# A decoder's six layers on one core: GpSimd's side work after the normalisations, a mask added by a product, and another order of the last stage's first part

## The chip, the cores and the metric

One core of one Trainium2 chip. The metric is the time of one execution on the device in microseconds. The core has five engines that each run their own list of instructions in order and wait for each other through semaphores: TensorE (PE, products and transposes, results to PSUM), VectorE (DVE), ScalarE (ACT), GpSimd (POOL) and SyncE (SP), which here issues transfers.

## The reference

The input `x` is (16, 256, 128), the context (16, 64, 96), all in float32. Six residual layers follow each other, each closed by a layer normalisation:

```python
x = _layernorm(x + _L0_attn_ref(...))    # linear attention with decay
x = _layernorm(x + _L0_xattn_ref(...))   # cross-attention, 8 heads, out @ Wo + bo
x = _layernorm(x + _L0_ffn_ref(...))     # 8 experts, top 2, gated slot attention
x = _layernorm(x + _L1_attn_ref(...))    # one head, identity masked
x = _layernorm(x + _L1_xattn_ref(...))   # cross-attention on layer-normalised inputs
x = _layernorm(x + _L1_ffn_ref(...))     # 16 heads plus 8 experts, top 2
```

The fourth layer is what the mask is for:

```python
attn = jnp.einsum('blh,bmh->blm', q / hidden, k)
attn = jnp.where(eye[None, :, :], mask_value, attn)   # -finfo.max on the diagonal
attn = jax.nn.softmax(attn, axis=-1)
return jnp.einsum('blm,bmh->blh', attn, v)
```

## The kernel before, in words

The 16 sequences are done in two rounds of 8; a round is 4 items of 2 sequences, an item is 4 tiles of 128 tokens. `xs` holds the normalised rows, `zs` what a layer adds up before its normalisation. All orders are written out by hand: in each round every engine runs `linear_attention`, `cross_attention` (c = 0), `experts`, `self_attention`, `cross_attention` (c = 1), `heads_and_experts`, and hands over by counting semaphores (`S["name"].at(now, n)` is "n in this round").

The normalisation (`normalise_item`, L1634) is four `tensor_scalar` instructions of VectorE of 128x128 for each item, from `zs` to `xs`, both in SBUF. In the first cross-attention all four items are normalised in a row. In the second, one item is normalised, and then each item's second normalisation (L1729, the product of `xs` and `again`) alternates with the next item's first. At its end, two items are normalised before the last item's sum is added up, two after it. VectorE then builds block-masked keys `x_K` (L1735).

GpSimd has three small jobs in a round beside the experts: `cross_attention` spreads the values over heads (`x_V`, L2212) as soon as ScalarE has kept them (`x_v`); `add_row` (L2219) writes `zs = xs + row`, a bias row, for each item as soon as it is normalised (`bo` after layer 1, `m_bv` after layer 5) or once the self-attention's values are kept (`s_bv`); `sum_of_experts` clears the spare columns of `m_V` (L2306, L2307) and later adds two sums. The values product L644 needs `x_V`. In the last stage the maxima (L2104) overwrite `xs`, so the first waits for the first `m_bv` row.

The self-attention: TensorE makes values (L505), then for each item the scores in PSUM (L962, four products of 256 columns). VectorE adds `no_self` (a mask of 128x512, L2065) into SBUF and takes the negated maxima of the rows (L2068); ScalarE takes the exponentials with sums (L1500); TensorE transposes them (L972).

The last stage begins on TensorE with transposes, queries (L992) and keys (L997) of item 0, then products from which VectorE takes row maxima (`first_maxima`, L1112), the logits of all tokens (L1022, 16 products of 8 columns), and more maxima, queries and keys. VectorE ranks the experts from the logits (`ranks`, L1781 to L1798, 4.8 us in a row), and keeps keys (`keep_keys`, L2086). ScalarE keeps queries and spreads quads of heads (`quad_of`, L1530, L1531). TensorE's list there:

```python
                first_maxima(now, 0)
                pe.wait_ge(*S["xT_kept"].at(now, 5 * ITEMS + 4))
                ...
                mm.then_inc(*S["logits"].up(now))
                first_maxima(now, 1)
                pe.wait_ge(*S["q_kept"].at(now, ITEMS + 1))
                queries(now, 1, 1)
                pe.wait_ge(*S["m_k_kept"].at(now, 1))
                keys(now, 1, 2)
                first_maxima(now, 2)
```

Of the kernel before, what the change touches and what calls it, by code (L numbers as in the profile page):

```python
# [17 lines left out]
P = 128  # L18
B, T, D = 16, 256, 128
# [51 lines left out]
           ("no_self", HALF * T)]  # L71
# [3 lines left out]
def _places(widths):  # L75
# [26 lines left out]
    4, "m_QK": 16, "m_max_scores": 64, "m_max_read": 64, "m_k_kept": 4, "m_v_made": 4, "m_mxT": 16, "m_v_kept":  # L102
# [71 lines left out]
def build(nc, x, ctx_tok, ctx_T, w_pack, w_ctx, col_pack, ctx_cols, const_pack, b_experts, out):  # L174
    ctx = ExitStack()
    with ctx:
# [93 lines left out]
        def XY(it):  # L270

            return PS[:, 2 * it:2 * it + 2, :]
# [222 lines left out]
        def _(pe):  # L495
# [449 lines left out]
            def self_attention(now):  # L945
# [12 lines left out]
                for it in items:  # L958
                    pe.wait_ge(*S["v_kept"].at(now, ITEMS + it + 1))
                    for t in tiles:  # L960
                        b = t // HALF
                        mm = pe.matmul(XY(it)[:, b, t % HALF * T:(t % HALF + 1) * T],  # L962
                                       lhsT=s_qT[it][:, t * P:(t + 1) * P], rhs=s_kT[it][:, b * T:(b + 1) * T],
                                       start=True, stop=True)
                    mm.then_inc(*S["s_scores"].up(now))
# [42 lines left out]
            def heads_and_experts(now):  # L1008
# [8 lines left out]
                first_maxima(now, 0)  # L1017
                pe.wait_ge(*S["xT_kept"].at(now, 5 * ITEMS + 4))
# [6 lines left out]
                first_maxima(now, 1)  # L1025
                pe.wait_ge(*S["q_kept"].at(now, ITEMS + 1))
                queries(now, 1, 1)
                pe.wait_ge(*S["m_k_kept"].at(now, 1))
                keys(now, 1, 2)
# [175 lines left out]
        def _(act):  # L1205
# [281 lines left out]
            def self_attention(now):  # L1487
# [9 lines left out]
                for it in items:  # L1497
                    act.wait_ge(*S["s_max"].at(now, it + 1))
                    for t in tiles:
                        e = act.activation(s_S[it][:, t], s_S[it][:, t], ACT.Exp, bias=s_mx[it][:, t:t + 1],  # L1500
                                           accum_out=s_sum[it][:, t:t + 1])
                    e.then_inc(*S["s_exp"].up(now))
# [55 lines left out]
            def heads_and_experts(now):  # L1558
# [5 lines left out]
                keep_in(now, 3)  # L1564
                quad_of(now, 0, 1)
                keep_queries(now, 1, 1)
# [43 lines left out]
        def _(v):  # L1610
# [436 lines left out]
            def self_attention(now):  # L2047
# [15 lines left out]
                for it in items:  # L2063
                    v.wait_ge(*S["s_scores"].at(now, it + 1))
                    v.tensor_tensor(s_S[it].rearrange("p (b t) n -> p b (t n)", b=IB), XY(it), over(K("no_self"), 1, IB),  # L2065
                                    ALU.add).then_inc(*own.next())
                    v.wait_ge(*own.all())
                    v.tensor_reduce(s_mx[it], s_S[it], AX.X, ALU.max, negate=True).then_inc(*S["s_max"].up(now))  # L2068
# [80 lines left out]
            def heads_and_experts(now):  # L2149
                keep_keys(now, 0, 2)  # L2150
                maxima(now, 0)
                maxima(now, 1)
                maxima(now, 2)
                maxima(now, 3)
                keep_keys(now, 1, 2)
# [49 lines left out]
        def _(pool):  # L2205
# [3 lines left out]
            def cross_attention(now, c):  # L2209
                for it in items:  # L2210
                    pool.wait_ge(*S["x_v"].at(now, c * ITEMS + it + 1))
                    pool.tensor_tensor(x_V[it], x_kv[it][:, D:].rearrange("p (b d) -> p b d", d=D),  # L2212
                                       over(K("v_heads"), 1, IB), ALU.mult).then_inc(*S["x_V"].up(now))
# [98 lines left out]
            for r in range(ROUNDS):  # L2312
                now = Now(r)
                cross_attention(now, 0)
                add_row(now, "bo", "x_made", 0)
                experts(now)
                add_row(now, "s_bv", "v_kept", ITEMS)
                cross_attention(now, 1)
                add_row(now, "m_bv", "x_made", 4 * ITEMS)
                sum_of_experts(now)  # L2320
# [82 lines left out]
```

## Time and profile before

| | |
|---|---|
| median of 3 runs | 1608.88 us (1608.01 to 1609.45) |
| the profiled execution | 1607.09 us, of which the span 1605.0 us |
| instructions | 30915 |
| busy in the span | TensorE 84%, VectorE 77%, ScalarE 58%, GpSimd 19% |
| granted TensorE clock, mean | 0.925 of full |
| share of the last chain | TensorE 65%, VectorE 27%, ScalarE 4% |

The page gives each engine's busy time, the chain of work that ended last (followed back from the last instruction to whatever released it) and the costliest groups by line. The chain can be listed in order of time; the timeline lists an engine's instructions with their idle time before them in brackets and what ended it; windows give busy time and granted clock of a stretch. Times in rows are in microseconds from the span's start. A float32 product shows as two records in the trace. The two rounds begin at 0 and near 790 us.

### The profile page before, as it was taken

What the parts mean: (1) busy time and instruction counts of PE and PEld (TensorE: products, weight loads), DVE (VectorE), ACT (ScalarE), POOL (GpSimd) and SP (SyncE); (2) the same over time, 40 slices, a digit from 0 to 9 for tenths busy, and PEclk for the clock granted to TensorE, in tenths of its full rate; (3) what the DMA queues carried; (4) which work ended last, traced back from release to release, by engine and by line L of the source; (5) the groups of instructions that cost most, each with busy time, mean ns of one, the idle gap of its engine ahead of it and who ended that gap; (6) DMA issues with size and microseconds to landing.
All of it is one profiled execution on the core that took longest, in us unless ns stands there. A gap on an engine that the chain in (4) does not pass through costs nothing.

```text
span 1605.0 us, 30915 instructions
## 1 busy us (share of the span) xinstructions
PE 1350.3 (84%) x12368; PEld 973.3 (61%) x12368; DVE 1241.8 (77%) x2497; ACT 923.6 (58%) x1831; POOL 302.3 (19%) x261
## 2 busy tenths in 40 slices
PE   4487799999987787989966869999999788689886
PEld 2466677777765654545445657777777566445443
DVE  0787799999876766777668769999998768667775
ACT  3553677777754554654463636777777456356543
POOL 0020453242431010000001014432424210100000
PEclk9777999999999887999986869999999998889999
DMA  9910111110100000000000001110110000000000
GB/s 303 284 29 1 40 57 36 36 44 28 31 24 1 11 1 1 2 1 1 2 26 1 1 10 50 44 47 28 42 30 26 19 1 1 1 1 2 1 1 27
DMA packets 79069, 51.89 MB, mean 32 GB/s; under 512 B 5968, under 2 KB 76521, under 8 KB 78672
## 3 DMA queue, kind: packets, MB, share of 16 engines
q1 hardware_dynamic: 74832, 41.81, 8.8%
q0 software_dynamic: 4096, 8.11, 1.7%
q8 instruction: 99, 1.62, 0.4%
q14 instruction: 42, 0.34, 0.1%
HBM read 19.19 MB, written 31.00 MB: 31 GB/s over the span
## 4 chain that ended last, share of the span: by engine, by line
PE 65%; DVE 27%; ACT 4%; issue 3%; SPq 1%; DMA 0%; DVEq 0%; ACTq 0%
PE PS L1123 8%; PE PS L853 8%; DVE arena L1956 5%; DVE xs L2104 4%; PE PS L1165 4%; PE PS L812 3%; PE PS L796 3%; PE PS L840 3%; DVE xs L1634 3%; PE PS L861 2%; PE PS L633 2%; PE PS L892 2%; DVE stats L1616 2%; PE PS L869 2%; PE PS L505 2%
## 5 line engine op out<-in xcount | busy, mean ns | idle before, releaser
L1555 ACT ACTIVATE arena<-PS 128x512 f32<-128x512 f32 x256 | 138.6, 594 | 146.9 <-PE PS L1123 146.9
L2104 DVE TENSOR_REDUCE xs<-PS 128x4 f32<-128x1024 f32 x128 | 156.0, 1224 | 71.3 <-PE PS L1112 71.3
L1123 PE MATMUL PS<-arena 32*128 32x256 f32 x1024 | 144.9, 402 | 27.4 <-DVE xs L2104 25.6
L1112 PE MATMUL PS<-arena 32*128 32x256 f32 x1024 | 144.0, 422 | 12.6 <-DVE xs L2104 9.7
L1123 PEld LDWEIGHTS PS<-arena 32*128 32x128 f32 x1024 | 92.6, 186 | 87.0 <-issue 82.3
L2268 POOL TENSOR_SCALAR arena<-arena 128x512 f32<-128x512 f32 x56 | 83.2, 1486 | 323.8 <-ACT arena L1410 323.8
L853 PE MATMUL PS<-arena 128*128 128x128 f32 (+1 forms) x1024 | 127.9, 278 | 12.7 <-DVE arena L1956 12.7
L853 PEld LDWEIGHTS PS<-arena 128*128 128x128 f32 x1024 | 119.1, 191 | 25.0 <-DVE arena L1956 24.8
L1956 DVE TENSOR_TENSOR arena<-PS,consts 128x1024 f32<-128x1024 f32 x64 | 78.4, 1224 | 42.8 <-PE PS L840 42.8
L1414 ACT ACTIVATE arena<-arena 128x512 f32<-128x512 f32 x64 | 40.3, 630 | 111.5 <-POOL arena L2268 89.9
L1112 PEld LDWEIGHTS PS<-arena 32*128 32x128 f32 x1024 | 86.9, 196 | 18.6 <-issue 14.3
L2227 POOL DMA_INDIRECT sent<-arena,row_no x64 | 65.5, 1023 | 155.1 <-DVE row_w L1917 68.3
L2310 POOL TENSOR_TENSOR arena<-arena 128x512 f32<-128x512 f32 x8 | 12.5, 1559 | 406.7 <-DVE arena L2130 406.7
L1963 DVE SCALAR_TENSOR_TENSOR arena<-PS,consts 128x1024 f32<-128x1024 f32 x64 | 77.7, 1215 | 2.9 <-PE PS L881 2.9
L2237 POOL DMA_INDIRECT arena<-made,row_no x64 | 72.7, 1136 | 34.5 <-issue 18.8
L2130 DVE SCALAR_TENSOR_TENSOR arena<-PS,r_w,arena 128x128 f32<-128x128 f32 x224 | 66.0, 343 | 14.4 <-PE PS L1184 14.4
L881 PE MATMUL PS<-arena 64*128 64x128 f32 x1024 | 74.4, 285 | 1.1
L1184 PE MATMUL PS<-weights,arena 128*128 128x512 f32 x128 | 72.0, 645 | 1.3 <-DVE zs L2138 1.3
L812 PE MATMUL PS<-arena,consts 128*128 128x512 f32 x128 | 69.0, 621 | 4.4 <-DVE arena L1932 4.4
L505 PE MATMUL PS<-weights,arena 128*128 128x128 f32 x384 | 53.8, 290 | 21.7 <-DVE arena L1839 12.5
L881 PEld LDWEIGHTS PS<-arena 64*128 64x128 f32 x1024 | 62.1, 187 | 15.3 <-ACT arena L1448 13.3
L505 PEld LDWEIGHTS PS<-weights,arena 128*128 128x128 f32 x384 | 48.4, 200 | 35.1 <-DVE arena L1839 15.7
(268 smaller groups left out, 3496.7 us busy)
## 6 DMA issues: line engine op xcount, KB each, us to landing
sent<-zero SPq DMA_DIRECT2D x8, 1024.0 KB, 10.3
made<-zero SPq DMA_DIRECT2D x8, 1024.0 KB, 10.2
made<-arena SPq DMA_DIRECT2D x60, 128.0 KB, 1.8
arena<-sent SPq DMA_DIRECT2D x52, 128.0 KB, 2.1
weights<-w_pack SPq DMA_DIRECT2D x1, 3592.0 KB, 11.5
x_in<-x SPq DMA_DIRECT2D x8, 256.0 KB, 5.9
out<-xs SPq DMA_DIRECT2D x8, 256.0 KB, 2.4
consts<-const_pack SPq DMA_DIRECT2D x1, 1317.0 KB, 13.4
```

The source lines that it names most:

```text
L505: mm = pe.matmul(dst[:, t * P:(t + 1) * P], lhsT=lhs[:, t * P:(t + 1) * P], rhs=w, start=True, stop=True)
L812: pe.matmul(bank(j, 3), lhsT=K("mid_sum"), rhs=g_sp[j][:, 1], start=True, stop=True).then_inc(*S["g_decay"].up(now))
L853: mm = pe.matmul(bank(j, 0)[:, at:end], lhsT=g_A[j][:, h, b], rhs=g_s[j][:, at:end], start=True, stop=True)
L881: mm = pe.matmul(bank(j, h % 2)[:, at:at + CAP], lhsT=g_sT[j][lanes, b, h // 2], rhs=g_qT[j][lanes, b, h // 2], start=True, stop=True)
L1112: mm = pe.matmul(max_banks(2 * m + part)[:, h % 2, t * T:(t + 1) * T], lhsT=m_Q[j][lanes, q, at:at + P], rhs=m_K[j][lanes, q, b * T:(b + 1 ...
L1123: mm = pe.matmul(PS[:, h, k * T:(k + 1) * T], lhsT=m_K[j][lanes, q, at:at + P], rhs=m_Q[j][lanes, q, b * T:(b + 1) * T], start=True, stop= ...
L1555: act.activation(m_P[i % 2][:, 4 * (g % 2) + h].rearrange("p k t -> p (k t)"), PS[:, h, :], ACT.Exp, scale=float(SD) ** -0.5).then_inc(*S[ ...
L1956: v.tensor_tensor(g_A[j], scores, over(over(K("causal"), 1, IB), 1, GH), ALU.mult).then_inc(*S["g_Am"].up(now))
L1963: v.scalar_tensor_tensor(by_head(u), in0=scores, scalar=-1.0, in1=over(K("causal"), 1, GH * IB), op0=ALU.mult, op1=ALU.mult).then_inc(*S[" ...
L2104: v.tensor_reduce(mx.rearrange("p t h -> p h t"), max_banks(s).rearrange("p h (t k) -> p h t k", k=T), AX.X, ALU.max, negate=True).then_in ...
L2237: pool.indirect_dma_start(out=g_rows[it][:, k, t % TILES], out_offset=None, in_=made, in_offset=bass.IndirectOffsetOnAxis(ap=row_no[:, k, ...
L2268: pool.tensor_scalar(g_ln[u % 2][:, 0], g_ln[u % 2][:, 0], 1e18, None, ALU.min).then_inc(*S["g_cut_qk"].up(now))
```

## The change

Three things at once.

- GpSimd waits. The spreading of values waits until all four items are normalised (for c = 0 the fourth `x_made`, for c = 1 the fourth `l_made`). The row `bo` is added to an item only once that item's first scores are made (`x_scores`). The rows `m_bv` wait until all four items of layer 5 are normalised.
- The mask. `no_self` becomes -1e30 times the 128x128 identity. TensorE adds it to the diagonal block of each tile's scores with a second product (`ident` as weights) in the same accumulation. VectorE takes the maxima directly from PSUM, and ScalarE's exponentials read PSUM.
- The last stage. TensorE makes queries, keys and maxima of item 1 ahead of the logits; ScalarE keeps these queries before a quad of item 0, and VectorE keeps the keys after two maxima in place of four.

```diff
@@ tensor, self_attention
-                        mm = pe.matmul(XY(it)[:, b, t % HALF * T:(t % HALF + 1) * T],
-                                       lhsT=s_qT[it][:, t * P:(t + 1) * P], rhs=s_kT[it][:, b * T:(b + 1) * T],
-                                       start=True, stop=True)
+                        k = t % HALF
+                        pe.matmul(XY(it)[:, b, k * T:(k + 1) * T], lhsT=s_qT[it][:, t * P:(t + 1) * P],
+                                  rhs=s_kT[it][:, b * T:(b + 1) * T], start=True, stop=False)
+                        mm = pe.matmul(XY(it)[:, b, k * T + k * P:k * T + (k + 1) * P], lhsT=ident, rhs=K("no_self"),
+                                       start=False, stop=True)
@@ tensor, heads_and_experts
                 first_maxima(now, 0)
+                pe.wait_ge(*S["q_kept"].at(now, ITEMS + 1))
+                queries(now, 1, 1)
+                pe.wait_ge(*S["m_k_kept"].at(now, 1))
+                keys(now, 1, 2)
+                first_maxima(now, 1)
                 pe.wait_ge(*S["xT_kept"].at(now, 5 * ITEMS + 4))
...
                 mm.then_inc(*S["logits"].up(now))
-                first_maxima(now, 1)
-                pe.wait_ge(*S["q_kept"].at(now, ITEMS + 1))
-                queries(now, 1, 1)
-                pe.wait_ge(*S["m_k_kept"].at(now, 1))
-                keys(now, 1, 2)
                 first_maxima(now, 2)
@@ scalar, self_attention
-                        e = act.activation(s_S[it][:, t], s_S[it][:, t], ACT.Exp, bias=s_mx[it][:, t:t + 1],
+                        scores = XY(it)[:, t // HALF, t % HALF * T:(t % HALF + 1) * T]
+                        e = act.activation(s_S[it][:, t], scores, ACT.Exp, bias=s_mx[it][:, t:t + 1],
@@ scalar, heads_and_experts
+                keep_queries(now, 1, 1)
                 quad_of(now, 0, 1)
-                keep_queries(now, 1, 1)
@@ vector, self_attention
-                    v.tensor_tensor(s_S[it].rearrange("p (b t) n -> p b (t n)", b=IB), XY(it), over(K("no_self"), 1, IB),
-                                    ALU.add).then_inc(*own.next())
-                    v.wait_ge(*own.all())
-                    v.tensor_reduce(s_mx[it], s_S[it], AX.X, ALU.max, negate=True).then_inc(*S["s_max"].up(now))
+                    v.tensor_reduce(s_mx[it].rearrange("p (b t) -> p b t", b=IB),
+                                    XY(it).rearrange("p b (t n) -> p b t n", n=T), AX.X, ALU.max, negate=True
+                                    ).then_inc(*S["s_max"].up(now))
@@ vector, heads_and_experts
                 maxima(now, 1)
+                keep_keys(now, 1, 2)
                 maxima(now, 2)
                 maxima(now, 3)
-                keep_keys(now, 1, 2)
@@ gpsimd
             def cross_attention(now, c):
+                if c:
+                    pool.wait_ge(*S["l_made"].at(now, ITEMS))
+                else:
+                    pool.wait_ge(*S["x_made"].at(now, ITEMS))
                 for it in items:
...
                 cross_attention(now, 0)
-                add_row(now, "bo", "x_made", 0)
+                add_row(now, "bo", "x_scores", 0)
                 experts(now)
                 add_row(now, "s_bv", "v_kept", ITEMS)
                 cross_attention(now, 1)
+                pool.wait_ge(*S["x_made"].at(now, 5 * ITEMS))
                 add_row(now, "m_bv", "x_made", 4 * ITEMS)
@@ constants
-           ("no_self", HALF * T)]
+           ("no_self", P)]
...
+        "no_self": -1e30 * np.eye(P, dtype=np.float32),
```

## Rows read from the trace of the kernel before

**Rows 1.** The page: busy time, share of the span and instructions of each engine.

```profile
PE 1350.3 (84%) x12368; PEld 973.3 (61%) x12368; DVE 1241.8 (77%) x2497; ACT 923.6 (58%) x1831; POOL 302.3 (19%) x261
```

**Rows 2.** The page: lines of the chain that ended last, shares of the span.

```profile
PE PS L1123 8%; PE PS L853 8%; DVE arena L1956 5%; DVE xs L2104 4%; PE PS L1165 4%; PE PS L812 3%; PE PS L796 3%; PE PS L840 3%; DVE xs L1634 3%; PE PS L861 2%; PE PS L633 2%; PE PS L892 2%; DVE stats L1616 2%; PE PS L869 2%; PE PS L505 2%
```

**Rows 3.** The chain in order of time at the load: start, us, what.

```profile
12.97 7.64 DMA x_in<-x
```

**Rows 4.** Windows at the load: stretch, busy times, clock, DMA share, GB/s.

```profile
8.00:12.00 4.00, 0.00 (x0) 0.00 (x0) 0.00 (x0) 0.00 (x0) 0.00 (x0) 1.00 0.99 372
```

**Rows 5.** The chain in order of time: the first round's normalisations.

```profile
87.53 7.48 DVE xs L1634 x16
489.92 2.02 DVE xs L1634 x8
537.54 1.78 DVE xs L1634 x4
585.22 2.80 DVE xs L1634 x8
```

**Rows 6.** Views of single lines: durations in ns min/median/max (first: 87 to 96 us).

```profile
L1634 DVE TENSOR_SCALAR xs<-zs,mv,rstd x16: 313/338/1186, 87.5 to 94.7; 128x128 f32<-128x128 f32 x16
L2219 POOL TENSOR_TENSOR zs<-xs,consts x24: 1083/1109/2211, 90.8 to 1381.3; 128x512 f32<-128x512 f32 x24
L2212 POOL TENSOR_TENSOR arena<-arena,consts x16: 636/640/795, 84.7 to 1327.0; 128x256 f32<-128x256 f32 x16
L1956 DVE TENSOR_TENSOR arena<-PS,consts x64: 1223/1224/1226, 174.8 to 1252.5; 128x1024 f32<-128x1024 f32 x64
```

**Rows 7.** Timeline: start, us, engine, line, tiles, [idle before <- what ended it].

```profile
93.68 1.02 PE L606 MATMUL PS<-arena,weights 128*128 128x512 f32 x2
...
95.09 2.21 POOL L2219 TENSOR_TENSOR zs<-xs,consts 128x512 f32<-128x512 f32 x1 [0.67 <-DVE xs L1634]
...
95.49 1.16 PE L620 MATMUL PS<-arena 32*128 32x128 f32 x16 [0.78 <-DVE arena L1735]
```

**Rows 8.** The chain in order of time: first products with spread values, second cross-attention.

```profile
566.22 0.57 PE PS L644 x8
```

**Rows 9.** The chain in order of time: the self-attention, first round.

```profile
507.69 3.57 PE PS L505 x32
511.26 1.74 PE PS L962 x8
513.03 1.24 DVE arena L2065
514.29 1.22 DVE arena L2068
...
522.70 2.09 ACT arena L1500 x8
```

**Rows 10.** The chain in order of time: the last stage's start, first round.

```profile
597.10 1.15 PE PS L1112 x16
598.25 3.91 PE PS L1022 x32
...
604.18 2.01 PE PS L992 x2
...
608.68 0.21 DVE r_lg L1781
...
615.98 2.09 PE PS L1112 x16
```

**Rows 11.** Timeline, VectorE: the first two maxima of the last stage.

```profile
598.28 2.36 DVE L2104 TENSOR_REDUCE xs<-PS 128x4 f32<-128x1024 f32 x2 [2.75 <-PE PS L1112]
```

**Rows 12.** Windows: busy us (count) of PE PEld DVE ACT POOL, clock, DMA, GB/s.

```profile
598.00:602.00 4.00, 4.00 (x40) 3.82 (x32) 2.36 (x2) 1.33 (x3) 0.00 (x0) 0.94 0.00 0
602.00:608.00 6.00, 6.00 (x25) 2.64 (x27) 2.42 (x3) 0.69 (x1) 0.00 (x0) 0.50 0.01 3
...
616.00:622.00 6.00, 6.00 (x23) 3.19 (x24) 3.03 (x4) 0.69 (x1) 0.00 (x0) 0.50 0.00 0
```

More of the change, by code:

```diff
@@ L101 @@
     "s_scores": 4, "s_exp": 4, "turned": 5, "s_PT_kept": 4, "c_made": 4, "cT_made": 4, "cT_kept": 4, "l_made":
-    4, "m_QK": 16, "m_max_scores": 64, "m_max_read": 64, "m_k_kept": 4, "m_v_made": 4, "m_mxT": 16, "m_v_kept":
+    4, "m_QK": 16, "m_max_scores": 64, "m_k_kept": 4, "m_max_read": 64, "m_v_made": 4, "m_mxT": 16, "m_v_kept":
     4, "m_q_less": 16, "m_scores": 128, "w_made": 2, "m_wT_kept": 1, "m_bias": 4, "m_exp": 128, "m_pv": 32,
@@ L2359 @@
     earlier = (p <= n).astype(np.float32)
-    own = np.zeros((P, HALF, T), np.float32)
-    for h in range(HALF):
-        own[np.arange(P), h, h * P + np.arange(P)] = -np.finfo(np.float32).max
     k = {
@@ L2371 @@
                                (P, EXPERTS * EXPERTS)),
-        "no_self": own.reshape(P, -1),
+        "no_self": -1e30 * np.eye(P, dtype=np.float32),
     }
```

## The prediction

> **What bounds the kernel now.** I read the page's busy shares first, then the chain that ended last, then the same chain in order of time around the places that the diff touches, and last the timeline and the windows there. TensorE is busy for 84% of the span and VectorE for 77% [rows 1]: neither fills it, so the order in which they hand work to each other decides. The chain's costliest lines are products and reductions of the experts and of the heads, which the change leaves alone; of the lines it touches, L1634 (the normalisation) carries 3% of the span [rows 2]. So a few microseconds at each touched place are all there is to win, and each place has to be read by itself: which engine ends last there? Everything happens in two rounds that look alike, so each price below is for one round and counts twice. A low TensorE clock (granted 0.5 of full, which is 1.2 of 2.4 GHz) comes and goes in the short stages [rows 12]; it returns below as a risk.
>
> **Part 1, GpSimd waits for the normalisations.** Sixteen normalising instructions of VectorE take 7.48 us in the first cross-attention, but eight take 2.02 us after the experts, where GpSimd does nothing with this memory, so sixteen should take 4.04 [rows 5]. The longest single one takes 1.19 us against a median of 0.34, about one GpSimd row (1.11 us median) [rows 6]. I read this as VectorE standing still behind a GpSimd instruction. In the same way four take 1.78 us in the second cross-attention (half of 2.02 would be 1.01) and eight take 2.80 us at its end [rows 5]. What this is worth is another sum.
>
> First cross-attention. VectorE would be done 7.48 - 4.04 = 3.4 us sooner, but the first scores (L620, at 95.49) come behind the second item's query product (L606), which starts at 93.68 and takes 1.02 us, to 94.70 [rows 7]. TensorE is idle for only 0.78 us before the scores, waiting for L1735 [rows 7]. Its own work was already as late as that, so 0.78 us is gained and the other 2.6 us become idle time of VectorE. From there TensorE runs the whole order of scores without a gap, so the 0.78 carries on.
>
> Second cross-attention: 1.78 - 1.01 = 0.77 us; VectorE alone leads to the first transposes there, through one short root of ScalarE that may keep 0.1, so I take 0.7. End of that attention: 2.80 - 2.02 = 0.78 us for the eight instructions ahead of the last item's sum. The eight behind it are off the chain, which goes on through ScalarE. Sum: 0.78 + 0.7 + 0.78 = 2.26 us per round, 4.5 for both. The ends: nothing at any of the three (0), or the whole of the waits (3.44 + 0.77 + 0.78 = 5.0 per round, 10.0); I stay near the middle because of the idle time in rows 7.
>
> What is queued behind the new waits on GpSimd: the spreading of the values (four of 0.64 us, 2.6 us), then the four bias rows (4.4 us) [rows 6], then in the first case the experts' sends, in the last case the clearing of the values' spare columns. Who waits: the first product with spread values (L644) runs at 566.22, over 20 us after the normalised rows (they start at 537.54) [rows 5, 8]. The first row `bo` is read by the sum after projection, later still. The rows `m_bv` would run some 4.4 us from the last normalisation; the first maxima, which overwrite `xs`, wait for the first of them only, and they start at 598.28 [rows 11], over 8 us after the first eight normalisations. No term for these. Beside other kinds of work nothing is lost: L1956, 64 adds of VectorE from PSUM in the experts, where GpSimd works beside it, takes 1.223 to 1.226 us always [rows 6]. And SyncE's transfers wait for none of this.
>
> A rule bears on what the moved rows now meet. At 95.09 a GpSimd row was released by the same normalisation as the first product for the keys (L1735), and it took 2.21 us where 1.11 is the median [rows 6, 7]; the scores that wait for L1735 are the ones at 95.49. So GpSimd gave way. The Trainium skill (SBUF — State Buffer, "Who interferes with whom") says that a VectorE instruction with two inputs in SBUF contends with a GpSimd instruction that reads SBUF, and that the order of issue decides who blocks. By it the spreading, now released beside L1735, could as well block VectorE; the row speaks for the other way round. The rival below has the price.
>
> **Part 2, the mask by a product.** Removed: per item one add of VectorE, 1.24 us [rows 9]. Added on TensorE: per item four products of 128 columns. Scores of an item are 8 records in 1.74 us; 32 records of 128-column products take 3.57 us, so eight more take 0.89 us, and an item takes 2.63 [rows 9]. Now VectorE paces: from the first scores' end at 513.00 to 522.66, four items, then ScalarE's exponentials of the last at 522.70 [rows 9]. After it TensorE paces: 511.26 + 4 x 2.63 = 521.78, plus one reduction of 1.24 is 523.02, so the last exponentials start 0.36 us later. They read PSUM in place of SBUF, for which I take nothing or a little off: +0.25 us per round, +0.5 in all. The step from a bound of VectorE to one of TensorE is why the saved add brings nothing. The ends: if the added products hid wholly behind the scores, ScalarE would pace (4 x 2.09 = 8.4 us from 514.3, so done at 522.7 where it was done at 524.8: -2.1 per round); if every added record took as long as one of the scores' (1.74 us more per item, 511.26 + 4 x 3.48 = 525.2), +3.7. I stay at the value from the 128-column products, which have the added ones' shape. `no_self` becomes 128 columns in place of 512: 196 KB less ahead of `x_in`, whose landing ends the load at 20.6 [rows 3]; at 372 GB/s [rows 4] that is 0.5 us, once. If the queue's issues and not its bytes pace it, 0.
>
> **Part 3, the reordered first part of the last stage.** Now TensorE does first maxima (1.15 us, from 597.10), logits (3.91 us), second maxima, queries and keys of item 1; VectorE's ranking starts at 608.68, after that item's keys, and TensorE's next maxima wait for it until 615.98 [rows 10]. After it: first maxima to 598.25; queries and keys at full clock, about 1 us each (the clock is 0.94 here, and at 0.50 the queries take 2.01) [rows 10, 12], to 600.2; VectorE's two maxima end at 598.28 + 2.36 = 600.64 [rows 11]; second maxima 1.15, to 601.8; logits 3.91, to 605.7; ranking from 605.85. Gain 608.68 - 605.85 = 2.8 us per round, 5.6 in all. VectorE's keys and next two maxima (2.36 again) fit between 600.64 and 605.7. What follows the ranking is in the same order as before and moves with it. The ends: +3.7 per round (low clock, below) to -5.8 (the stretch after the ranking at full clock, below).
>
> **The sum.** -4.5 - 5.6 + 0.5 - 0.5 = -10.1 us. Against the profiled execution that is 1607.1 to 1597.0; the median of the runs is 1.8 us above it, so I give 1608.9 - 10.1 = 1598.8.
>
> **Rivals.**
> - *More than that: the clock after the ranking.* TensorE is idle before 615.98 and then runs at 0.50 to 622 [rows 10, 12]. If the shorter idle time keeps the full clock, some 6 us of work take 3: -3 per round, 1592.8. For it: the idle time shrinks by about 3 us. Against: the logits leave the low clock behind them now (0.94, then 0.50 [rows 12]) and will do so again, only later. Reading the chain's 7.48 us as all gain would also end here (10.0 in place of 4.5: 1593.3). Chance 0.2.
> - *Less: GpSimd starts its spreading ahead of L1735.* Up to 4 x 0.64 = 2.6 us of VectorE in each cross-attention. The first has 2.6 us of idle time for it by the sum above, the second none: +2.6 per round, 1604.0. Against it stands the row at 95.09. The waiting moved rather than removed. Likewise if the order in part 3 brings nothing: 1604.4. Together 0.17.
> - *Slower: the low clock where TensorE newly sets the pace.* Places: scores with mask, and queries, keys, second maxima, logits of the new order. Price in the last stage: 598.25 + 2 x 2.01 + 2 x 1.15 + 2 x 3.91 = 612.4, 3.7 later than 608.68 in place of 2.8 sooner; in the scores six low microseconds cost 3. Both in both rounds: 7.4 + 5.6 + 6 = 19.0 against the sum of 10.1: 1617.8. It decides only if more than 10.1 us are lost, so it needs both places; the last stage alone gives 1611.8, which is no change. For it: the low stretches of rows 12 lie close by. Against: before them the clock was 0.94, and TensorE has less idle time in the new order. Chance 0.04 slower, 0.08 no change.
> - *The change doesn't do what it says*: the instructions of GpSimd land beside VectorE's normalisations all the same. Not possible here: each engine runs its own list in order, and the new waits name the last normalisation.
>
> **How the numbers follow.** Forecast case 0.51 (its own range 1595 to 1602), more 0.2, less 0.17, no change 0.08, slower 0.04. Low stretches of the clock elsewhere will also fall on other work once all is shifted, some 3 us either way. The range leaves out the slower cases and the far end of more: 1590.5 to 1606.0, which takes in the masked scores' upper end (2 x 3.45 us over the sum). Above 0.2% of the time (3.2 us), about what a measurement of this kernel can tell from no change, is faster: 0.88; same 0.08; slower 0.04.
>
> **What would show it.** In the profile after: no normalising instruction above 0.4 us; sixteen in about 4.1 us, yet the first scores only 0.8 us closer to them; VectorE idle between reductions of the scores and TensorE without a gap there; the ranking starting about 2.8 us sooner after the first maxima. I am wrong if L1735 or L1729 grow, if the last exponentials start over 1 us away from where I put them, or if the low clock covers the logits.

## The result, and the profile of the changed kernel

| | before | after |
|---|---|---|
| median | 1609.16 us (1608.01 to 1610.92) | 1586.53 us (1585.27 to 1587.93) |
| the profiled execution | 1607.09 us, span 1605.0 us | 1585.79 us, span 1584.0 us |
| granted TensorE clock, mean | 0.925 | 0.934 |

The ratio of the times is 0.9859, with a 95% interval of 0.9841 to 0.9876. The kernel is 22.6 us faster where 10.1 were forecast, and 1586.5 lies below the range of 1590.5 to 1606.0.

The page of the changed kernel, first the busy times, then the chain by engine and by line (answering to [rows 1, 2]):

```profile
PE 1342.3 (85%) x12432; PEld 974.6 (62%) x12432; DVE 1224.0 (77%) x2489; ACT 922.1 (58%) x1831; POOL 302.2 (19%) x261
...
PE 68%; DVE 24%; ACT 4%; issue 3%; SPq 1%; DMA 0%; DVEq 0%; ACTq 0%
PE PS L1125 8%; PE PS L853 8%; DVE arena L1959 5%; DVE xs L2106 5%; PE PS L1167 4%; PE PS L812 3%; PE PS L796 3%; PE PS L840 3%; PE PS L861 2%; PE PS L892 2%; PE PS L633 2%; PE PS L869 2%; PE PS L505 2%; PE PS L822 2%; PE PS L804 2%
```

TensorE has 64 more records (32 added products) and yet is busy for 8 us less (1350.3 before). That is the first sign of something beside the three edits: products that nobody edited got shorter. The normalisation (now L1637) is gone from the chain's costliest lines.

Next, the chain of the changed kernel in order of time (start, us, what), at the landmarks of [rows 3, 5, 8 to 11]:

```profile
19.85 3.65 PE PS L499 x16
...
98.53 2.57 PE PS L620 x46
...
106.02 3.60 PE PS L633 x16
...
120.19 1.95 ACT arena L1300 x2
...
485.85 2.03 DVE xs L1637 x8
...
501.92 3.57 PE PS L505 x32
...
517.27 1.94 ACT arena L1503 x8
...
536.71 1.71 PE PS L606 x2
...
578.16 2.03 DVE xs L1637 x8
...
583.13 2.08 PE PS L994 x2
...
594.10 3.76 PE PS L1029 x32
...
602.77 2.36 DVE xs L2106 x2
...
605.26 2.09 PE PS L1114 x16
...
799.07 3.53 PE PS L499 x16
```

The same places in the kernel before, as far as they are not in the rows ahead (lines there are up to three lower, seven at the logits):

```profile
20.75 3.65 PE PS L499 x16
...
100.24 2.57 PE PS L620 x46
...
107.73 3.65 PE PS L633 x16
...
124.36 1.95 ACT arena L1298 x2
...
543.19 1.71 PE PS L606 x2
...
590.96 2.07 PE PS L992 x2
...
613.48 2.36 DVE xs L2104 x2
...
809.82 3.55 PE PS L499 x16
```

Subtracting start from start gives how much earlier each place is; the difference to the place above is what the step between them brought:

| place (first round) | before | after | earlier | this step | forecast |
|---|---|---|---|---|---|
| first transposes after the load | 20.75 | 19.85 | 0.90 | 0.90 | 0.5 |
| scores, first cross-attention | 100.24 | 98.53 | 1.71 | 0.81 | 0.78 |
| its last exponentials | 124.36 | 120.19 | 4.17 | **2.46** | none |
| values of the self-attention (L505) | 507.69 | 501.92 | 5.77 | **1.60** | none |
| its last exponentials | 522.70 | 517.27 | 5.43 | -0.34 | -0.36 |
| queries, second cross-attention (L606) | 543.19 | 536.71 | 6.48 | 1.05 | 0.7 |
| its last normalisations | 585.22 | 578.16 | 7.06 | 0.58 | none |
| queries, last stage | 590.96 | 583.13 | 7.83 | 0.77 | 0.78 |
| maxima behind the ranking | 613.48 | 602.77 | 10.71 | 2.88 | 2.8 |
| second round | 809.82 | 799.07 | 10.75 | 0.04 | none |

The second round brings 10.2 us more, at the same places (2.44 and 1.62 at the two bold ones); the spans differ by 21.0. So the bold steps hold 4.1 us in each round, 8.1 in all, and the other 12.9 us stand against a forecast of 10.1. All this is read from one execution of each kernel; a second look at the changed kernel follows under *Idle time ahead of the normalisations*. Where the bold ones come from is seen in windows of TensorE: stretch, its length, busy time (instructions), granted clock, DMA share, GB/s. The kernel before:

```profile
104.00:106.00 2.00, 0.53 (x5) 1.00 0.00 0
106.00:107.00 1.00, 0.53 (x5) 0.79 0.00 0
...
110.00:115.00 5.00, 5.00 (x31) 0.50 0.01 3
```

And the changed kernel:

```profile
104.00:106.00 2.00, 0.82 (x8) 1.00 0.00 0
106.00:107.00 1.00, 0.98 (x5) 0.52 0.00 0
...
110.00:115.00 5.00, 4.88 (x74) 1.00 0.01 3
```

In both the clock falls to its lower level (1.2 of 2.4 GHz) between 106 and 107. Before, it stays there beyond 115; after, it is back before 110, and in the same five microseconds 74 records of products stand in place of 31. Nothing in the change touches these products. Likewise the clock was 0.68 from 500 to 504, in the middle of the projections ahead of the self-attention (499 to 508), and is 1.00 over all of them after (495 to 502). Over the span, a mean of 0.925 is 15% of 1605 us, 241 us, at the lower level; 0.934 is 209 us (both with TensorE's idle time in them, so the difference of 32 us is not a saving).

### The profile page after: what moved, and what is told of

It reads as the page before. It is cut to its first block, busy times and chain, and to the rows that moved or that the text cites. A ratio compares the mean times of both kernels' runs of the same rounds, so it can differ in the third digit from the quotient of the medians.

```text
span 1584.0 us, 31040 instructions
## 1 busy us (share of the span) xinstructions
PE 1342.3 (85%) x12432; PEld 974.6 (62%) x12432; DVE 1224.0 (77%) x2489; ACT 922.1 (58%) x1831; POOL 302.2 (19%) x261
## 4 chain that ended last, share of the span: by engine, by line
PE 68%; DVE 24%; ACT 4%; issue 3%; SPq 1%; DMA 0%; DVEq 0%; ACTq 0%
PE PS L1125 8%; PE PS L853 8%; DVE arena L1959 5%; DVE xs L2106 5%; PE PS L1167 4%; PE PS L812 3%; PE PS L796 3%; PE PS L840 3%; PE PS L861 2%; PE PS L892 2%; PE PS L633 2%; PE PS L869 2%; PE PS L505 2%; PE PS L822 2%; PE PS L804 2%
## 5 line engine op out<-in xcount | busy, mean ns | idle before, releaser
L1114 PEld LDWEIGHTS PS<-arena 32*128 32x128 f32 x1024 | 86.7, 194 | 13.9 <-issue 10.3
L505 PE MATMUL PS<-weights,arena 128*128 128x128 f32 x384 | 53.5, 289 | 21.7 <-DVE arena L1842 12.5
## 6 DMA issues: line engine op xcount, KB each, us to landing
made<-zero SPq DMA_DIRECT2D x8, 1024.0 KB, 10.2
```

The source lines that it names most:

```text
L505: mm = pe.matmul(dst[:, t * P:(t + 1) * P], lhsT=lhs[:, t * P:(t + 1) * P], rhs=w, start=True, stop=True)
L1114: mm = pe.matmul(max_banks(2 * m + part)[:, h % 2, t * T:(t + 1) * T], lhsT=m_Q[j][lanes, q, at:at + P], rhs=m_K[j][lanes, q, b * T:(b + 1 ...
```

## The experiments

The theory after the result: the edits brought what the sum said, and the surplus of some 8 us is TensorE's low clock, which lies in other places and for shorter once the work ahead of it comes at another time. The rival: the surplus belongs to the edits themselves (GpSimd beside other work, fewer VectorE instructions), so each edit alone shows its share and the shares add up. First each edit alone, and everything but the waits, all timed against the kernel before on one chip (1608.61 us there).

**The three waits alone.**

```diff
+                if c:
+                    pool.wait_ge(*S["l_made"].at(now, ITEMS))
+                else:
+                    pool.wait_ge(*S["x_made"].at(now, ITEMS))
...
-                add_row(now, "bo", "x_made", 0)
+                add_row(now, "bo", "x_scores", 0)
...
+                pool.wait_ge(*S["x_made"].at(now, 5 * ITEMS))
```

> The kernel before with GpSimd's three waits alone; mask and last stage as before. Read from the two traces, the waits' own path gains are about 1.0 us (first scores), 0.9 (second cross-attention's start) and 0.8 (its end) per round, 5.4 in all. Left over in the result are 8.3 us: 2.45 per round in the first cross-attention and 1.7 per round in the self-attention's projections, both where a stretch of low TensorE clock got shorter. Theory W (the surplus belongs to the waits): this kernel shows all of it, -13 to -14 us, about 1595.5. Theory P (low stretches merely fall on other work once the work is shifted by any cause): -5.4 plus anything from 0 to -8, and the two stretches differ from those of the changed kernel in at least one place.

Measured: 1605.13 us, ratio 0.9975 (0.9965 to 0.9984), 3.5 us. The low stretch of the first cross-attention is short here (clock 1.00 from 110 to 115), which should have made it more than the 4.5 us of the sum. But the clock is now low over the logits. The chain of this kernel around them, start, us, what:

```profile
586.02 2.08 PE PS L992 x2
...
593.31 5.74 PE PS L1022 x32
...
603.08 1.72 PE PS L997 x2
...
605.57 0.21 DVE r_lg L1781
```

The logits take 5.74 us against 3.91 [rows 10]; from the queries to the ranking it is 19.6 us against 17.7. What the clock gave at one place it took at another.

**The mask alone**, as in the change (TensorE's second product, maxima and exponentials from PSUM, 128 columns of mask).

```diff
-                    v.tensor_tensor(s_S[it].rearrange("p (b t) n -> p b (t n)", b=IB), XY(it), over(K("no_self"), 1, IB),
-                                    ALU.add).then_inc(*own.next())
...
+                        mm = pe.matmul(XY(it)[:, b, k * T + k * P:k * T + (k + 1) * P], lhsT=ident, rhs=K("no_self"),
+                                       start=False, stop=True)
```

> The kernel before with the mask by a product and its smaller constants alone. Path: load 0.8 us sooner once, the last exponentials 0.35 later per round: -0.1 us. Theory W: within 1 us of before (1608 to 1610), low stretches as before. Theory P: the 0.8 us shift at the load alone can change where low stretches fall, so up to -5 us; the first cross-attention is the place to look, since nothing else of this edit comes ahead of it.

Measured: 1605.06 us, ratio 0.9981 (0.9971 to 0.9990): 3.6 us, where the path had 0.1.

**The order alone**, on TensorE, ScalarE and VectorE as in the change.

```diff
                 first_maxima(now, 0)
+                queries(now, 1, 1)
+                keys(now, 1, 2)
+                first_maxima(now, 1)
...
-                first_maxima(now, 1)
-                queries(now, 1, 1)
-                keys(now, 1, 2)
```

> The kernel before with the reordered first part of the last stage alone. Both theories: 2.9 us per round where the ranking starts, -5.8 in all, 1603.3. Theory W: no more than that. Theory P: in the second round the low stretches may fall elsewhere, up to 4 us more or less; in the first round nothing ahead of the last stage can differ.

Measured: 1602.18 us, ratio 0.9958 (0.9943 to 0.9972): 6.4 us, where the path had 5.8, with a wide spread of 1597.87 to 1605.29. The profiled execution is the slowest of the five.

**Everything but the waits**: the changed kernel without the lines of the first experiment.

```diff
-                    pool.wait_ge(*S["l_made"].at(now, ITEMS))
...
-                    pool.wait_ge(*S["x_made"].at(now, ITEMS))
...
-                add_row(now, "bo", "x_scores", 0)
+                add_row(now, "bo", "x_made", 0)
...
-                pool.wait_ge(*S["x_made"].at(now, 5 * ITEMS))
```

> The changed kernel without GpSimd's three waits (mask and order stay). Theory W: 13.5 us slower than the changed kernel, 1600 us, that is -9 against before at most; the two shortened low stretches are long again. Theory P: the loss is 5.4 plus 0 to 8, and the low stretches are neither those of before nor those of after.

Measured: 1594.71 us, ratio 0.9928 (0.9910 to 0.9947). The single edits bring 3.5, 3.6 and 6.4 us, 13.5 in sum, and 22.6 together; mask and order bring 10.0 singly and 13.9 together. So the shares don't add up, and the rival falls. In all three kernels without the waits the low stretch of the first cross-attention is as long as before.

A second group on another chip (before: 1609.09 us) asked which wait it is, and tried the mask in other ways.

**The first wait only**: the kernel before with the wait for c = 0 and `bo` behind the scores.

```diff
+                if not c:
+                    pool.wait_ge(*S["x_made"].at(now, ITEMS))
...
-                add_row(now, "bo", "x_made", 0)
+                add_row(now, "bo", "x_scores", 0)
```

> The kernel before with only the waits of the first cross-attention (spreading after the fourth normalised item, row bo after the first scores). In the four runs so far the low stretch inside the first cross-attention lasted 10.2 us without these waits (before, mask only, order only, all but waits; both rounds) and 3.4 us with them (changed kernel, waits only). If that stretch hangs on these waits: 3.4 us again in both rounds, the first values product 3.4 us sooner in the first round as in the run with all waits, and about -7 us per execution, less what the clock takes back elsewhere. If it hung on launch-to-launch luck: 10.2 us in at least one round, and -2 us in all.

Measured: 1599.18 us, ratio 0.9947 (0.9931 to 0.9964): 9.9 us, more than twice what all three waits gave. The low stretch of the first cross-attention is short, and the logits take 3.73 us. From the queries to the ranking it is 16.3 us (587.45 to 603.77), where the kernel with all three waits took 19.6. So two more waits, which shorten the path, made the kernel slower by some 6 us (on two chips), most of it because they moved the logits and the queries and keys of item 1 under the low clock.

**Idle time ahead of the normalisations**, in the changed kernel, to shift the work back.

```diff
+                if s == 0:
+                    for k in range(16):
+                        i = v.memset(idle[:, k:k + 1], 0.0)
+                    i.then_inc(*own.next())
+                    v.wait_ge(*own.all())
```

> The changed kernel with 16 tiny clears on VectorE ahead of the first layer's sums, some 1 us of delay per round and nothing else; GpSimd's waits stay, so nothing stands beside the normalisations. Theory P2 (the low stretch of the first cross-attention ends early because TensorE's dense work now begins when the stretch begins, 1 us sooner than before): the delay brings the long stretch back, +1 and +2.5 per round, +7 in all, 1593. Theory W (freedom from GpSimd is what counts): +1 per round, +2, 1588.5.

Measured: 1585.54 us, ratio 0.9860 (0.9844 to 0.9877). Inconclusive: the sixteen memsets took 0.28 us together, and VectorE had to wait for TensorE there in any case, so no delay reached the chain. It serves as a second look at the changed kernel on this chip, and a telling one. The span is within 0.6 us of the first (1583.4 and 1584.0), yet the first round's low stretches lie elsewhere: the clock is 0.51 from 494.5 to 498 in the projections ahead of the self-attention, so the bold 1.60 us are missing there, and the queries and keys behind the ranking are short. Its chain:

```profile
607.32 2.09 PE PS L1115 x16
609.41 1.68 PE PS L995 x2
611.09 0.86 PE PS L1000 x2
```

In the first profile the same two took 2.01 and 1.71 us, as before the change. From the maxima behind the ranking to the second round's first transposes it is 193.5 us here and was 196.3 in both first profiles. The run with two added reductions (below) shows this second pattern too. So the surplus is the clock's in both, but only its share in the first cross-attention stays in its place.

**Waits and order, without the mask's product**, in the changed kernel.

```diff
-                        mm = pe.matmul(XY(it)[:, b, k * T + k * P:k * T + (k + 1) * P], lhsT=ident, rhs=K("no_self"),
-                                       start=False, stop=True)
...
+                    v.tensor_tensor(s_S[it].rearrange("p (b t) n -> p b (t n)", b=IB), XY(it), over(K("no_self"), 1, IB),
+                                    ALU.add).then_inc(*own.next())
```

> The changed kernel without the product for the mask (VectorE adds the 128x512 mask again, full constants). Path: the last exponentials 0.35 us sooner per round, the load 0.8 later once: 0 to +1 against the changed kernel, 1586 to 1588. If the mask part owns a share of the surplus through the clock in the self-attention's projections or after them: 3 to 8 us slower.

Measured: 1586.68 us, ratio 0.9863 (0.9847 to 0.9880). Against the 1585.54 above the mask part is worth about 1 us at most; its sum said 0.

**The mask on the diagonal blocks only.** VectorE adds the 128-column mask in PSUM to the four blocks of an item that need it; TensorE's second product goes.

```diff
-                        mm = pe.matmul(XY(it)[:, b, k * T + k * P:k * T + (k + 1) * P], lhsT=ident, rhs=K("no_self"),
-                                       start=False, stop=True)
+                        mm = pe.matmul(XY(it)[:, b, k * T:(k + 1) * T], lhsT=s_qT[it][:, t * P:(t + 1) * P],
+                                       rhs=s_kT[it][:, b * T:(b + 1) * T], start=True, stop=True)
...
+                    own_blocks = XY(it).rearrange("p b (q n) -> p b q n", n=P)[:, :, 0:4:3]
+                    v.tensor_tensor(own_blocks, own_blocks, over(over(K("no_self"), 1, IB), 2, HALF), ALU.add
+                                    ).then_inc(*own.next())
+                    v.wait_ge(*own.all())
```

> The changed kernel with the mask added by VectorE in PSUM, on the two diagonal blocks of a sequence alone (512 columns an item in place of 1024, small constants kept), no product for it. My forecast's account says that TensorE's 2.63 us an item sets the pace of the masked scores; then VectorE's 0.7 + 1.24 = 1.9 is below ScalarE's 2.09 and ScalarE paces: the last exponentials some 1.9 us sooner per round, -3.8, 1582.7. If the pace was set otherwise: no gain.

Measured: 1581.53 us, ratio 0.9827 (0.9811 to 0.9843), the fastest median of the study and 4 us below the changed kernel's 1585.54 on this chip. Its chain through the self-attention:

```profile
501.29 3.57 PE PS L505 x32
504.86 1.74 PE PS L963 x8
...
506.62 0.71 DVE PS L2067
...
507.36 1.24 DVE arena L2070
...
508.62 7.54 ACT arena L1501 x32
```

The add on 512 of an item's 1024 columns takes 0.71 us where the whole took 1.24. Now neither TensorE nor VectorE but ScalarE sets the pace: 32 exponentials without a gap. From the values (L505) to the end of the exponentials it is 14.9 us, where the changed kernel takes 17.3 (501.92 to 517.27 + 1.94). That is 2.4 us a round, 4.8 in both; 4.0 arrived.

A third group (before: 1608.18 us) put the theory to the test by adding work. The sum had said that VectorE's saved time in the first cross-attention is mostly idle. So two extra reductions of 1024 constant columns (1.24 us each for VectorE, 2.5 together) should nearly fit into that idle time, and three (3.7) should not. If it is the time at which TensorE's work comes that makes the low stretch short, three must bring the long one back, though GpSimd still keeps away.

**Two reductions between the normalisations and the masked keys**, in the changed kernel.

```diff
+                if not c:
+                    for k in range(2):
+                        at = 0 + 2 * now.round + k
+                        v.tensor_reduce(idle[:, at:at + 1], consts[:, 0:1024], AX.X, ALU.max)
```

> The same with two reductions, 2.4 us, which is less than the slack of 2.6 us. My account of the forecast says that the first scores don't move: 0, within 1 us of the changed kernel, 1586.5, low stretches as there. If the chain's reading is right after all (VectorE's whole time ahead of them counts): +2.4 per round, 1591.3.

Measured: 1587.38 us, ratio 0.9869 (0.9853 to 0.9885): 5 us of added work in two rounds cost 0.9 against the changed kernel's 1586.53 and 1.8 against its second look, 1585.54, both on other chips. From the round's first transposes to the first scores (L620) it is 73.8 and 73.4 us, where the changed kernel took 73.9 and 73.1.

**Three of them** (`range(3)`).

> The changed kernel, where VectorE makes three reductions of 1024 constants (1.22 us each, 3.7 us) behind the first cross-attention's normalisations, about as long as GpSimd held it up before (3.4 us), with no GpSimd beside it. The slack ahead of the first scores is some 2.6 us, so these start about 1 us late. Theory P2 (what counts is only when the work reaches the low stretch inside this attention): the stretch grows from 3.4 to 10.2 us again, +1 and +2.5 per round, +7: 1593.5. Theory W (the port, not the time): +1 per round, 1588.5.

Measured: 1592.52 us, ratio 0.9903 (0.9886 to 0.9919), 5.1 us above the run with two. Windows of TensorE, first with two reductions, then with three:

```profile
110.00:115.00 5.00, 4.88 (x67) 0.99 0.01 3
```

```profile
110.00:115.00 5.00, 5.00 (x33) 0.50 0.01 3
```

One instruction of 1.24 us a round is 2.5 us of work; it cost 5.1, and the long low stretch is back in both rounds. Measured from the round's first transposes, the first scores come 0.7 and 0.9 us later than with two reductions, and the last products of the first cross-attention (L649) 3.3 and 3.5 us later; the 2.6 us in between are the long stretch's price in each round. This is the shortest proof: no wait, no order and no mask differ between these two kernels.

**The waits, and one more reduction on VectorE's path** at the end of the second cross-attention, against the kernel with the three waits alone.

```diff
+                    v.tensor_reduce(r_rank[:, 0, 0:1], consts[:, 0:1024], AX.X, ALU.max).then_inc(*own.next())
```

> The kernel with GpSimd's waits alone (1605.1), plus one reduction of 1.24 us on VectorE's path at the end of the second cross-attention, so that the last stage starts 1.2 us later per round. In that kernel a low stretch of 10.2 us lies over the last stage's first queries, logits and second maxima in both rounds, and costs 1.9 us per round against before. Theory P: the later start moves the work off it; +2.5 by the path, -3.8 or more by the clock: no slower than 1605. If the costs at the clock had nothing to do with timing: 1607.6.

Measured: 1600.17 us, ratio 0.9945 (0.9928 to 0.9962). With more work it is 5.0 us faster than with the waits alone (1605.13, on another chip, whose kernel before was 0.4 us slower). Its chain at the same place:

```profile
588.36 2.08 PE PS L992 x2
...
595.65 3.67 PE PS L1022 x32
...
603.07 0.87 PE PS L997 x2
...
604.72 0.21 DVE r_lg L1782
```

The logits are back at 3.67 us, the keys of item 1 at 0.87 in place of 1.72, and from the queries to the ranking it is 16.4 us in place of 19.6. That is about the price of the two added waits, and no edit owns it.

**Only the first wait, with mask and order**: the changed kernel without the other two waits.

```diff
-                if c:
-                    pool.wait_ge(*S["l_made"].at(now, ITEMS))
-                else:
+                if not c:
                     pool.wait_ge(*S["x_made"].at(now, ITEMS))
...
-                pool.wait_ge(*S["x_made"].at(now, 5 * ITEMS))
```

> The changed kernel without the waits of the second cross-attention (its spreading and the m_bv rows go as before). By the path these waits are worth 0.9 and 0.8 us per round: +3.4, 1590.0. Theory P: plus whatever the clock takes, up to 8 us either way, and the low stretches differ from the changed kernel's only behind the self-attention.

Measured: 1581.88 us (1580.94 to 1592.79; one of the executions is the high one), ratio 0.9853 (0.9814 to 0.9893). By the path it should have been 3.4 us slower than the changed kernel; it is 4.6 us faster. The high execution ran at a mean granted clock of 0.928 and the other three (1580.94 to 1582.47) at 0.938: one program on one chip, 10 to 12 us apart with no edit at all.

**And with the mask on the blocks** (before: 1609.64 us): this kernel, with the edit of the mask on the blocks as well.

```diff
+                    v.tensor_tensor(own_blocks, own_blocks, over(over(K("no_self"), 1, IB), 2, HALF), ALU.add
+                                    ).then_inc(*own.next())
```

> The first cross-attention's waits, the mask added by VectorE on the diagonal blocks in PSUM, and the new order; no waits in the second cross-attention. The run with the blocks was 5.0 us under the changed kernel, the one without the second waits 4.6 under it. If both were path gains they would add: 1577. By the path only the blocks gain (1.9 per round) and the missing waits lose (0.9 + 0.8 per round); the rest of both came from low stretches, which the shift deals anew. So theory P: anywhere from 1577 to 1587, low stretches behind the self-attention unlike those of either run.

Measured: 1587.62 us, ratio 0.9871 (0.9854 to 0.9887), at the upper end of what was expected. The block mask, worth 4 us above, here goes with a time 5.7 us longer (4.3 if each is taken against the kernel before on its own chip). Windows of TensorE, first without the block mask, then with it:

```profile
530.00:580.00 50.00, 39.96 (x415) 0.93 0.04 9
580.00:640.00 60.00, 48.58 (x394) 0.89 0.00 1
```

```profile
530.00:580.00 50.00, 39.91 (x389) 0.86 0.04 9
580.00:640.00 60.00, 47.78 (x362) 0.83 0.00 1
```

The block mask ends the self-attention sooner, and the stages behind it then get a lower clock. The gains of the two edits don't add up, as those of the three in the change did not.

## Why the prediction was right or wrong

**Right: faster, and by which steps.** The longest of the sixteen normalisations is now 349 ns, and they run in a row (the line's instructions in the first cross-attention: ns min/median/max):

```profile
L1637 DVE TENSOR_SCALAR xs<-zs,mv,rstd x16: 314/346/349, 86.8 to 90.6; 128x128 f32<-128x128 f32 x16
```

VectorE was done 3.4 us sooner, and the scores came 0.81 us sooner, where 0.78 was said: the other 2.6 us were idle time. That two added reductions cost only 0.9 us shows this directly. The end of the second cross-attention gave 0.77 for 0.78, its start 1.05 for 0.7, with 0.58 more inside it that the sum did not have. Of these 0.93 us too much the clock has 0.8: the transposes (L499) took 0.88 us for 1.12, the second pair of queries (L606) 1.05 for 1.50, the products L633 3.50 for 3.65, all of them unedited.

**Right: the bound's change in the masked scores.** TensorE paces at 2.62 us an item, as the timeline of VectorE shows:

```profile
513.39 1.22 DVE L2068 TENSOR_REDUCE arena<-PS 128x4 f32<-128x1024 f32 x1 [1.40 <-PE PS L965]
516.01 1.23 DVE L2068 TENSOR_REDUCE arena<-PS 128x4 f32<-128x1024 f32 x1 [1.40 <-PE PS L965]
```

VectorE waits 1.40 us for each item's last product; the last exponentials start 0.34 us later where 0.36 was said. The lower end of that step, ScalarE as the pacemaker and 2.1 us less, is what the mask on the blocks reached.

**Right: the order.** 2.88 us for 2.8. Logits and second maxima stayed at the full clock for the most part (L1029 took 3.76 us), and the low stretch came behind them.

**Wrong: the size of one term.** The step that failed is the last one of the sum's margins: "Low stretches of the clock elsewhere will also fall on other work once all is shifted, some 3 us either way." It measured 8.1 us, and it fell to one side: 2.46 + 1.60 us in the first round, 2.44 + 1.62 in the second. With the 0.8 us in each of the two second cross-attentions it is 9.8. The first cross-attention's share came in both rounds, so it counts twice, and 3 us for everything was too little for a kernel in which 241 us lie at the lower clock. The rest of the miss is 0.4 us at the second round's first scores (1.22 where 0.78 was said) and 0.4 at the load. The load's 0.90 us should not be read as bytes saved: the first transposes start at 19.83 to 20.89 us (mean 20.38) in the nine kernels with the small mask and at 20.26 to 21.11 (mean 20.72) in the six with the large one, so what the smaller mask brings there is within the spread. The rival *More than that* was the right kind, and its place was wrong in the first profile: the maxima behind the ranking still take 2.09 us, as before, and the queries after them 2.0. In the second look the maxima take 2.09 as well, but the stretch behind them gave 2.8 us in the first round and nothing in the second, against its -3 per round. What came in every kernel whose first wait was not held up, the first cross-attention's share, no rival named.

**The rival of less.** "I am wrong if L1735 grow" came true without harm. In the second cross-attention the spreading was released beside the masked keys (now L1738). Timeline of GpSimd and VectorE there:

```profile
539.49 3.09 POOL L2218 TENSOR_TENSOR arena<-arena,consts 128x256 f32<-128x256 f32 x4 [31.72 <-DVE arena L1732]
```

```profile
539.33 2.75 DVE L1738 TENSOR_TENSOR arena<-arena,consts 128x256 f32<-128x256 f32 x4
```

VectorE's four took 2.75 us in place of 1.42, GpSimd's four 3.09 in place of 2.56 (4 x 0.64): here both gave way. In the first cross-attention VectorE's four took 1.43 us as before, and GpSimd's 3.49. The rule of the Trainium skill (SBUF — State Buffer, "Who interferes with whom") that two inputs in SBUF contend with GpSimd's reads is borne out; the row at 95.09 alone would have said that GpSimd always yields. That the order of issue decides who blocks is not what these rows show: VectorE's first started 0.2 us ahead of GpSimd's first in both places, and in one it kept its pace while GpSimd's first took 1.70 us, in the other both were slower. The 1.3 us cost nothing, since TensorE was still at the queries (L606) and came to the scores at 540.32, with the first item's keys ready.

**What stays open.** That the clock makes the surplus is shown by the two runs that differ in one reduction, and by the added work that gained 5 us. The stretch in the first cross-attention was short in all ten kernels with the first wait that were not held back by three reductions, long in the four without it and in the one held back. What goes with it is how closely TensorE's work follows on itself there: from the first to the last of that attention's sixteen transposes (L499) it is 6.3 to 6.7 us in both rounds of the ten, and 7.6 in both rounds of the five. When the transposes begin, counted from the round's first, does not part them (67.9 to 69.5 us in the ten, 67.7 to 69.5 in the five). Why the clock answers as it does is not shown. Why the projections ahead of the self-attention got their full clock, and where the last stage's low stretches fall, was not settled: it differs between kernels with the same code there, and between the two profiles of the changed kernel, and I have no rule from these runs that would tell it ahead. Each kernel has one profile, so how its other executions deal their low stretches is not known.

## What to carry to other kernels

Read each touched place by the wait that ends last: that gave the first round's first scores, the end of the second cross-attention, the masked scores and the order within 0.1 us each. But where a kernel spends a sixth of its time at the lower TensorE clock in short stages, a shift of a microsecond deals the low stretches anew. Over 13 kernels that moved the time by some 6 us with no edit to answer for it, and one program by 10 us between its executions: carry such a term with that size, on both sides, and take more than one profile before a gain is given to a place. And when two edits are compared there, compare their landmarks on the chain, not their times, and don't add up gains that were measured singly.

## What the runs showed of the hardware

- In each kernel's profile the first cross-attention's low stretch was long in both rounds or short in both. Elsewhere the rounds can differ: in the second look at the changed kernel the projections had one in the first round alone.
- Added work can gain: 1.24 us a round of useless reduction made one kernel 5.0 us faster (1605.13 to 1600.17, on two chips) and another 5.1 us slower (1587.38 to 1592.52).
- A VectorE product and a GpSimd product that both read two tiles in SBUF can slow each other: in the second cross-attention 0.86 us in place of 0.42 for VectorE's 256 columns, 0.82 in place of 0.64 for GpSimd's. In the first, VectorE's stay at 0.42, and the GpSimd product that met them took 1.70 and 1.76 in the two rounds.
- An add on strided blocks in PSUM, 512 columns, takes 0.69 to 0.71 us, and sixteen memsets of one column take 0.28 us together.
